# Layer 1's second norm moved by chunks into the attention scan, and the final combine moved to diagonal products

### Which function is being tuned?

```python
x  = x + ga * attn(layernorm(x) * (1 + ca) + sa)     # layer 1: a scan over 8 chunks of 64 tokens
h  = layernorm(x) * (1 + cb) + sb                    # the second norm
logits = h @ Wg                                      # 8 experts
vals, idx = top_k(softmax(logits), 2); w = vals / (sum(vals) + 1e-9)
pos = cumsum(one_hot(idx)) - 1 + counts; keep = pos < 256
out = sum over experts e: (w * keep)[:, e] * (gelu(h @ W1[e] + b1[e]) @ W2[e] + b2[e])
x  = x + gb * out
```

### Which lines change?

The second norm goes by chunks of four tiles: chunk c's statistics, root, scaling and modulation are placed in later turns of the scan, in new small tiles, and its rows are stored by one transfer per chunk. The chunks' turns and logits follow the scan's last products. The last four steps are reordered and alternate between two PSUM banks and two SBUF buffers. One barrier is left out. In the last stage TensorE multiplies the returned rows with diagonal matrices of the weights (made by VectorE between the experts) and sums both results in PSUM; VectorE gates and adds to x. Layer 1's expert weights W1 load once the last x is added, W2 behind the last chunk's store.

```diff
 # SyncE
-            sp.dma_start(w1s ...); for bp: wait h_ready; store a quarter of xc to h_dram[1]; w2s
+            def store_rows(c):
+                sp.wait_ge(h_ready, c + 1)
+                sp.dma_start(h_dram[1].rearrange("(b t p) c -> p b t c", b=BP, p=P)[:, :, c, :], second_rows(c)[0]).then_inc(h_stored[0], 16)
+            for c in range(NC - 1):
+                store_rows(c)
+            sp.wait_ge(x_added, T)
...
+            store_rows(NC - 1)
 # GpSimd
-            add_shift(1, SB)
+            def second_scale(c):
+                rows, scale, shift = second_rows(c)
+                pool.wait_ge(n2_normed, BP + c + 1)
+                pool.tensor_tensor(rows, rows, scale, ALU.mult).then_inc(n2_scaled, 1)
+            def second_shift(c):
...
+                pool.tensor_tensor(rows, rows, shift, ALU.add).then_inc(h_ready, 1)
+                if (c := group_of(i, -11, 0, NC - 4)) is not None:
+                    second_scale(c)
+                if (c := group_of(i, -13, 0, NC - 4)) is not None:
+                    second_shift(c)
 # ScalarE
-            normalise()
-            out_of_turn()
+            def second_norm(c):
+                act.wait_ge(n2_rated, BP + c + 1)
+                act.wait_ge(pe_pv, min(4 * c + 4, TU))
...
+                for bp in range(BP):
+                    t = bp * NC + c
+                    last = act.activation(hT[:, t * P:(t + 1) * P], x_sb[:, t * C:(t + 1) * C], ACT.Identity,
+                                          scale=n2_rstd[c % 2][:, bp:bp + 1], bias=n2_bias[c % 2][:, bp:bp + 1])
+                last.then_inc(n2_normed, 1)
+                if (c := group_of(i, -9, 0, NC - 3)) is not None:
+                    second_root(c)
+                if (c := group_of(i, -10, 0, NC - 3)) is not None:
+                    second_norm(c)
 # VectorE
-            layer_norm(1, CB)
+                if (c := group_of(i, -8, 0, NC - 3)) is not None:
+                    second_rate(c)
+                if (c := group_of(i, -5, 0, NC - 2)) is not None:
+                    second_measure(c)
 # TensorE, behind the last full turn
-            for t in range(TU, T): states_q(t); y_of(t)
-            turn_and_gate(wg1)
+            y_of(TU - 1); states_q(TU); grad_in(TU - 1); y_of(TU); last_logits(T - 1); grad_out(TU - 1)
+            states_q(TU + 1); states_q(TU + 2); second_turn(0); y_of(TU + 1); states_q(TU + 3)
+            second_turn(1); y_of(TU + 2); y_of(TU + 3); second_turn(2); second_logits(0)
+            for c in range(3, NC):
+                second_turn(c)
+                second_logits(c - 2)
 # the last stage
-            ScalarE: back1 second rows * wk; VectorE: first * wk, + second, * gate; GpSimd: x += back1
+            VectorE, between the experts:
+                dve.tensor_tensor(weights[n]..., over_t(ident[:, :], NC), wk[...]..., ALU.mult)
+            TensorE:
+            for bp in range(BP):
+                pe.wait_ge(y_in[bp], 32)
+                for t in range(NC):
+                    for k in range(2):
+                        at = (2 * bp + k) * W8 + t * C
+                        mm = pe.matmul(ps[bp][:, t * C:(t + 1) * C], weights[k * BP + bp][:, t * P:(t + 1) * P], back1[:, at:at + C],
+                                       start=(k == 0), stop=(k == 1))
+                mm.then_inc(y_sum, 1)
+            VectorE: back1 = ps[bp] * gate; x += back1
```

More of the change, by code:

```diff
@@ L147, in program @@
         t_exp_f = route[:, 864:904]
+        wg1 = route[:, 992:1000]
         w1s = view(24064, E * F1)
@@ L166, in program @@
         back1 = view(0, 2 * BP * W8)
+        weights = [view(at, W8) for at in (8192, 9216, 10240, 11264, 12288, 13312, 28160, 29184)]
         h_dram = [nc.dram_tensor(f"h_rows{f}", (B * L, C), F32, kind="Internal").ap() for f in range(2)]
@@ L175, in program @@
         group_stats, group_mv, group_rstd, group_bias = (small[:, a:b] for a, b in ((0, 24), (24, 32), (32, 36), (36, 40)))
+        n2_stats, n2_mv, n2_rstd, n2_bias = ([route[:, 904 + 40 * u + a:904 + 40 * u + b] for u in range(2)]
+                                             for a, b in ((0, 24), (24, 32), (32, 36), (36, 40)))
+        hq = view(6144, T * P)
         qk = [view(2048 * u, 2048) for u in range(2)]
@@ L184, in program @@
         oT, w_outT = view(13312, 1024), view(14336, 1024)
+        last_oT = oT, w_outT
         zs_at, eye_at = 15360, 23488
@@ L210, in program @@
         mod_mm, mod_out, cols_set = sem("mod_mm"), sem("mod_out"), sem("cols_set")
-        ln_scaled, h_ready = sem("ln_scaled"), sem("h_ready")
+        h_ready = sem("h_ready")
+        n2_measured, n2_var, n2_std, n2_rated, n2_normed, n2_scaled, n2_turned, n2_out = (
+            x[1] for x in (fr_measured, fr_var, fr_std, fr_rates, fr_normed, fr_normed_too, fr_turned, fr_hT))
         a0_exp, a0_par, a0_sq, a0_up, a0_rms, a0_rec, a0_scaled, a0_scan, a0_spread, a0_y, a0_gates, a0_shifted, a0_added = (
@@ L231, in program @@
         slots_in = [sem(f"slots_in{e}") for e in range(AHEAD)]
-        y_zeroed, y_sum, y_second, x_final = (
-            sem(n) for n in ("y_zeroed", "y_sum", "y_second", "x_final"))
+        y_zeroed, y_sum, weights_made, x_final = (
+            sem(n) for n in ("y_zeroed", "y_sum", "weights_made", "x_final"))
         y_scattered = [sem(f"y_scattered{u}") for u in range(2)]
@@ L283, in y_bank, with o_bank, oT_buffer @@
             n = t - TU
-            return ps[1][:, 0:C] if n < 0 else ps[2 - n // 2][:, n % 2 * 512:n % 2 * 512 + C]
+            return ps[1][:, 0:C] if n < 0 else ps[2][:, n % 2 * 512:n % 2 * 512 + C]
+        def o_bank(t):
+            return ps[0] if t < TU else ps[(t + 1) % 2]
+        def oT_buffer(t):
+            return oT if t < TU else last_oT[t % 2]
         def group_of(i, ahead, first, n=NC):
@@ L291, in group_tiles, with second_rows @@
             return back[c % 2].rearrange("p (b c) -> p b c", c=C), x3, mod[0][:, :].rearrange("p (b j c) -> p b j c", j=6, c=C)[:, :, GB, :]
+        def second_rows(c):
+            rows = hT[:, 0:T * P].rearrange("p (b t c) -> p b t c", b=BP, t=NC)[:, :, c, :]
+            m = mod[1][:, :].rearrange("p (b j c) -> p b j c", j=6, c=C)
+            return rows, m[:, :, CB, :], m[:, :, SB, :]
         def apart(eng):
@@ L387, in _ @@
             finish(sp, 3)
+            sp.dma_start(wg1, A["L1_ffn_Wg"]).then_inc(gw, 16)
             sp.wait_ge(x_added, 1)
@@ L400, in _ @@
             sp.dma_start(w1s.rearrange("c (e f) -> c e f", e=E), A["L1_ffn_W1"].rearrange("e c f -> c e f")).then_inc(f1_b, 16)
[L401 to L404, removed]
+            store_rows(NC - 1)
             sp.dma_start(w2s.rearrange("r (e j c) -> r e j c", e=E, j=4),
                          A["L1_ffn_W2"].rearrange("e (j r) c -> r e j c", r=P)).then_inc(f1_b, 16)
+            finish(sp, 4)
             finish(sp, 5)
-            finish(sp, 6)
             for bp in range(BP):
@@ L420, in _ @@
                              ).then_inc(out_sem, 16)
-            finish(sp, 7)
+            finish(sp, 6)
             sp.wait_ge(out_sem, 16 * B)
@@ L467, in _ @@
             finish(pool, 1)
[L469 to L472, removed]
             def rows_of(table, n):
@@ L561, in group_add @@
                 pool.tensor_tensor(x3, x3, b3, ALU.add).then_inc(group_taken, 1)
+            def second_scale(c):
[3 more added lines that the diff above has]
+            def second_shift(c):
+                rows, scale, shift = second_rows(c)
+                pool.wait_ge(n2_scaled, BP + c + 1)
+                pool.tensor_tensor(rows, rows, shift, ALU.add).then_inc(h_ready, 1)
             for i in range(-1, TU - 1):
@@ L583, in _ @@
                     scale_v(i)
+                if (c := group_of(i, -11, 0, NC - 4)) is not None:
+                    second_scale(c)
+                if (c := group_of(i, -13, 0, NC - 4)) is not None:
+                    second_shift(c)
+            second_scale(NC - 4)
             scale_k(TU - 1)
+            second_shift(NC - 4)
             normalise_p(TU, 0, pq_norm)
             decay_in(TU - 1)
+            scale_v(TU - 1)
+            make_g(TU - 1)
             decay_out(TU - 1)
-            make_g(TU - 1)
-            scale_v(TU - 1)
             normalise_p(TU, 1, pk_norm)
@@ L592, in _ @@
             normalise_p(TU + 1, 0, pq_norm)
+            second_scale(NC - 3)
             add_y(TU)
+            normalise_p(TU + 1, 1, pk_norm)
+            second_shift(NC - 3)
             add_y(TU + 1)
-            normalise_p(TU + 1, 1, pk_norm)
             add_y(TU + 2)
+            second_scale(NC - 2)
             add_y(TU + 3)
+            second_shift(NC - 2)
+            second_scale(NC - 1)
+            second_shift(NC - 1)
             finish(pool, 4)
-            add_shift(1, SB)
-            finish(pool, 5)
-            pool.wait_ge(h_stored[0], 96)
+            pool.wait_ge(h_stored[0], 32 + 16 * NC)
             def fetch_rows(e):
@@ L627, in _ @@
                 pool.wait_ge(y_scattered[u], 16 * E)
```

(198 more changed lines are left out.)

24 lines of the change are left out of this document (1 added, 23 removed).

### Where does the old version spend its time?

How to read it: one execution, slowest core, us unless ns; L and a number is a source line. 1 busy time by engine, 2 the same in 40 slices (tenths; PEclk the granted TensorE clock), 3 DMA queues, 4 the chain that set the end, 5 groups by cost and what they waited for, 6 DMA issues and landing times. The chain is left out here.

```text
span 925.8 us, 33607 instructions
## 1 busy us (share of the span) xinstructions
PE 698.2 (75%) x14509; PEld 629.5 (68%) x14511; DVE 684.1 (74%) x1053; ACT 470.9 (51%) x662; POOL 558.7 (60%) x404
## 2 busy tenths in 40 slices
PE   4367539926889999999999999999999870804910
PEld 2146428826879999889989988988998760803910
DVE  3787655537869999889988998989898837393226
ACT  5466214415747766666775775775665424201422
POOL 3011057434678899889798888768878741204624
PEclk9676659977989999999999999999999995555965
DMA  7731143411060000000000000000000004501155
GB/s 189 233 75 55 46 93 83 79 52 32 6 186 6 10 6 7 10 6 6 10 6 6 4 4 4 3 4 4 3 4 4 3 3 137 159 0 29 46 152 137
DMA packets 67530, 43.99 MB, mean 48 GB/s; under 512 B 21936, under 2 KB 62144, under 8 KB 67264
## 3 DMA queue, kind: packets, MB, share of 16 engines
q1 hardware_dynamic: 64064, 35.11, 14.2%
q0 software_dynamic: 3328, 6.82, 3.3%
HBM read 27.76 MB, written 14.16 MB: 45 GB/s over the span
## 5 line engine op out<-in xcount | busy, mean ns | idle before, releaser
L1778 PE MATMUL psum<-hT,w_qkv 128*128 128x128 f32 x1408 | 172.6, 279 | 2.1 <-DVE arena L1283 1.6
L1778 PEld LDWEIGHTS psum<-hT,w_qkv 128*128 128x128 f32 x1408 | 163.3, 193 | 5.2 <-DVE arena L1283 1.8
L541 POOL TENSOR_TENSOR arena<-arena,small 128x1024 f32<-128x1024 f32 x56 | 106.0, 1915 | 51.9 <-DVE small L1296 51.9
L520 POOL TENSOR_TENSOR arena<-arena 128x1024 f32<-128x1024 f32 x56 | 106.7, 1906 | 21.8 <-ACT arena L855 21.6
L506 POOL TENSOR_TENSOR arena<-arena 128x1024 f32<-128x1024 f32 x56 | 106.6, 1904 | 0.0
L1289 DVE TENSOR_REDUCE small<-arena 128x16 f32<-128x1024 f32 x60 | 73.2, 1220 | 12.0 <-ACT arena L844 9.6
L545 POOL TENSOR_TENSOR arena<-arena 128x1024 f32<-128x1024 f32 x28 | 65.8, 2352 | 20.0 <-DVE arena L1316 20.0
L1277 DVE TENSOR_REDUCE small<-psum 128x16 f32<-128x1024 f32 x60 | 72.8, 1215 | 2.9 <-PE psum L1878 2.9
L824 ACT ACTIVATE arena<-psum 128x1024 f32<-128x1024 f32 x28 | 28.7, 1026 | 85.4 <-PE psum L1778 85.4
L1283 DVE TENSOR_TENSOR arena<-psum,small 128x1024 f32<-128x1024 f32 x60 | 70.5, 1216 | 0.1
L1811 PE MATMUL psum<-arena 64*128 64x64 f32 x1344 | 62.5, 231 | 10.2 <-issue 8.7
(11 more groups left out here) (317 smaller groups left out, 1614.6 us busy)
## 6 DMA issues: line engine op xcount, KB each, us to landing
h_rows<-arena SPq DMA_DIRECT2D x8, 512.0 KB, 3.3
y_rows<-hT SPq DMA_DIRECT2D x8, 512.0 KB, 6.7
arena<-y_rows SPq DMA_DIRECT2D x8, 512.0 KB, 7.2
o_rows<-arena SPq DMA_DIRECT2D x10, 256.0 KB, 2.4
x_sb<-in_L_attn_u SPq DMA_DIRECT2D x8, 256.0 KB, 4.6
arena<-in_W_inT SPq DMA_DIRECT2D x16, 128.0 KB
arena<-in_W_out SPq DMA_DIRECT2D x64, 32.0 KB
arena<-in_L_ffn_W SPq DMA_DIRECT2D x1, 2048.0 KB, 10.2
```

The lines of the kernel that those rows point to most:

```text
L520: pool.tensor_tensor(x3, x3, lr[:, tile_of(t) * 32 + k * H:tile_of(t) * 32 + k * H + H].unsqueeze(2).to_broadcast([P, H, D]), ALU.mult).th ...
L541: pool.tensor_tensor(z4, z4, r3.unsqueeze(3).to_broadcast([P, 8, 2, CH]), ALU.mult).then_inc(done, 1)
L1778: mm = pe.matmul(ps[bank][:, p * P:(p + 1) * P], w_qkv[:, j * HD + p * P:j * HD + (p + 1) * P], hT[:, at:at + P], start=True, stop=True)
```

### How fast was the old version?

| | us |
|---|---|
| median of three runs | 920.94 |
| profiled execution: its own time | 927.5 |
| profiled execution: its span in the trace | 925.8 |
| PE busy, share of span | 698.2, 75% |
| DVE busy, share of span | 684.1, 74% |
| POOL busy, share of span | 558.7, 60% |
| ACT busy, share of span | 470.9, 51% |

### What was expected?

The largest cost was taken to be the 42.4 us wait behind the scan, afterwards set by TensorE's remaining turns and logits. Gap, last steps, last stage and scan charge: 920.9 - 30 - 1 - 1 + 3.5 = 892.5 us, between 885 and 901.

### Did it help?

Run time went down by 3.8%.

The changed kernel takes 887.61 us (median of four runs, 884.35 to 890.38) against 921.57 us in the same series: a ratio of 0.962, 95% interval 0.9579 to 0.966: 34 us less by the medians, 3.8% less by the ratio. One execution of the kernel before, in the last experiment's series, fell in a slow state at 2290.12 us and is left out of the ratio there.

The account below looks back on a forecast made before the run.

Parts of the forecast that it names:

- The gap: Last addition into x to logits' copy: 42.4 us falls to about 12, set by TensorE's remaining turns and logits; 30 gained.
- The charge on the scan: Chunked norm inside the scan, VectorE and TensorE with little slack: 0.6 us for each of six chunks, 3.5 us lost.
- The danger named as the strongest: Chunks' work on the scan's path, 7 us for each of seven, last products at half clock: about 948 us; slower 0.02.
- The last steps in a new order: The scan's reordered last steps may give 1 us more.
- The last stage: Diagonal products end about 21 us after first rows land, gate and addition add 2.5: 23.5 against 24.7, gain 1 us.
- The diagonals fit between the experts: VectorE's making of the diagonal matrices between the experts fits there; no time was charged for it.

Follow-up runs that it names:

- the last experiment: The changed kernel with its last stage put back, but the last addition to x on VectorE in place of GpSimd: 886.63 us, ratio 0.9582.

### Why was the prediction right, and where it was not?

The prediction was 892.5 us, between 885 and 901, and the kernel takes 887.6. The main cause was named and holds: behind the scan 42.4 us passed between the last addition into x and the copy of the logits, with the norm of all 32 tiles, their turns and logits in a row, and 14.7 us pass now. That is 27.7 us of the 37.3 by which the two profiled executions differ. With the same chunked norm put behind the scan the stretch took 28.9 us and the kernel 902.1 us. So 14.2 us come from doing seven chunks during the scan, and 13.5 us from the form alone: no barrier, four tiles instead of 32 before the first scaling, and modulation, turn (transposition on TensorE) and logits of different chunks side by side. No run took these three apart.

**The gap, 30 us expected, 27.7 found.** That TensorE's remaining turns and logits would be the limit, and not the last chunk's own chain, was right: with the logits of seven chunks multiplied twice the stretch grew by 10.3 us, and TensorE was busy for 24.93 of its 24.97 us. Its size was put at 12 us, as six turns and eight chunks' logits at full clock, and is 14.7. The work was less: five turns and a little over seven chunks' logits. But TensorE ran at half clock from 762.6 us to the end of the stretch, where a chunk's logits take 1.71 us in place of 0.96 and its turn 1.09 in place of 0.63. With the full-clock times of these rows the stretch would have taken about 10.5 us (an estimate), so the half clock, which this term left out, cost about 4 us.

**The charge on the scan, 3.5 us expected, none found in the full turns.** This step failed. It counted 0.6 us for each of six chunks because VectorE and TensorE are nearly full. The 26 turns up to the 27th addition took 465.8 us with the norm in them, 466.5 us with the norm taken out, and 467.8 us before. Over all seven traces they took 463.4 to 467.8 us, so the 2.0 us between before and after are not more than their spread. These turns hold the whole norm of four chunks: a busy share near nine tenths on VectorE still had room for about 2 us of work once in four turns, and so had ScalarE and GpSimd. Which chain of waits sets the length of a turn, no run shows. The danger named as the strongest, 7 us a chunk on the scan's path and some 948 us in all, did not come either, except that the last products did run at half clock.

**The last steps in a new order, 1 us expected, 1.3 found, and more behind it.** The steps from the 27th addition to the last took 40.2 us before, 38.9 in the changed kernel's profiled execution, and 36.0 to 37.2 us in four traces of kernels with the same scan and last steps. With the norm taken out they took 35.7 us. The changed kernel's execution had a stretch at half clock there, from 745.5 to 752.4 us, which the four did not have; before had one too, from 740.4 to 743.8 us. So at full clock the steps gain 3.0 to 4.2 us on the one trace of before, some of it the clock's, and the norm of the last chunks costs them 0.3 to 1.5 us. That the profiled pair gave 1.3 us, close to the 1 us expected, is luck.

**The last stage, 1 us expected, 6.1 found.** This term was the most mis-sized: the 64 products took 16.0 us, not 21. The clock was assumed to come back 10 us after the first product, as at the start of the experts; it came back after 3.1 us, which is worth about 3.5 us. And 16 products were priced at 3.9 us at full clock, from an expert's row; here they took 3.58 us, four times, which is 1.3 us more. What the new stage is better than is another matter, and the prediction did not ask why the old one was slow. With the old stage in place and only GpSimd's addition moved to VectorE, the stage took 21.0 us in place of 24.7: VectorE's sum had stood at 3.25 us beside GpSimd's addition and needs 1.23 us alone. The Trainium skill, "SBUF — State Buffer", section "SBUF: two separate sides", says that GpSimd, where it reads SBUF, and a VectorE operation with two inputs in SBUF take one pair of ports by an exclusive lock for a whole instruction. The traces agree: the addition starts 0.86 us ahead of the sum, takes 3.01 us in all (2.34 us alone; VectorE's weighting pass is under way for its first 0.8 us), and the sum ends 1.10 us after it, about the time that it needs alone.

**The diagonals fit between the experts: half right.** The experts' products take as long as before, 36.3 us against 36.4 from the first to the last. But a matrix made beside an indirect transfer stretches its issue on GpSimd from 1.0 to as much as 1.9 us, and GpSimd's issues run almost without a pause there. In the changed kernel the last scatter ended 5.5 us after the last product of the experts, before 4.3. With the matrices made later no issue was stretched. Among traces in which the clock came back equally late in the experts (10.2 to 10.7 us after their first product), the stretch of gathers and scatters took 46.1 and 46.2 us with the matrices and 44.5 and 44.7 us without: they cost 1.5 us. That leaves 4.6 of the 6.1 us. The totals do not separate it: with the old last stage the kernel took 889.4 us, 1.8 us more than the changed one by the medians and 4 us by the ratios, with intervals that overlap. The old stage with only the addition moved to VectorE took 886.6 us, which cannot be told from the changed kernel.

The forecast gain was 28.4 us (its terms add up to 28.5); 37.3 us were found between the profiled executions and 34.0 between the medians. Between the traces the errors are 5.5 us in the scan, 5.1 in the last stage and 0.3 in the last steps to the one side, 2.3 in the gap and 1.5 between the experts to the other; 1.7 us lie ahead of anything that was changed.

What stays open: why the clock fell behind the scan while TensorE was at work. In the changed kernel it fell at 762.6 us, with TensorE busy for 1.81 of the 2 us before 762. With the logits multiplied twice it fell at 760.9 us though TensorE had no pause; most of its time went to logits, whose products have 8 columns. In all five traces with the norm in the scan it fell 3.3 to 4.0 us behind the last addition and 0.6 to 1.3 us behind the issue of W1's load (in the changed kernel the DMA share goes from 0.51 to 0.82 there). With the norm behind the scan it fell after 3.0 us, before that load and with TensorE idle for 3.8 us; in the kernel before it fell after 4.0 us, with TensorE idle for 4.8 us. No run moved the load by itself, put other products there or tried to hold the clock up. Nor was the new order of the last steps run by itself, without the chunks.

### What carries over to other kernels?

Work that stands in a row behind a full loop is worth moving into the loop in pieces even where every engine there looks busy: here the norm of four chunks in the full turns cost nothing measurable, and that of three more, mostly in the last steps, at most 1.5 us where the clock stayed up. Look then for the engine that inherits the queue, and double a cost of its to see whether it is the end: 28 products added to TensorE's tail made the stretch 10.3 us longer. Before giving work to another engine, look at a pass that takes longer in one place than in another (3.25 against 1.23 us): taking away its neighbour brought more than half of the gain of the larger rewrite.

### What did the runs show of the hardware?

- A VectorE operation on four elements per partition took 0.16 us alone and 1.27 us beside GpSimd's pass over 512 (with the norm behind the scan, each of several chunks). The operation reads two tiles. A reciprocal of the same four elements, which reads one, took 0.15 us beside the same kind of pass, so it is not every small operation that waits.
- The granted clock of TensorE came back from half (1.2 GHz) to full (2.4 GHz) at very different distances from the first product after a pause: 2.9, 3.1, 4.0 and 5.9 us in the last stage of four kernels that have the same products there, and 4.2 to 10.7 us at the start of the experts, where TensorE has pauses. The Trainium skill, "TensorE: Matmul & The Clock Gate", section "What's actually happening", says that one kernel runs different numbers of its first matmuls at half clock from run to run; the traces here, one of each kernel, spread too, by 3.0 us in the last stage.
- The granted clock also fell while TensorE was at work. In the changed kernel's windows from 746 to 752 us it is 0.50 with TensorE busy for 5.85 of 6 us. A window with 0.42 of 2 us busy lies ahead of it (742 to 744 us), but with the matrices made later that window had 0.15 us busy and the clock stayed at 1.00. With the logits multiplied twice it fell with no pause at all (window, its length, busy us of PE, PEld, DVE, ACT and POOL with their instructions, clock, DMA share, GB/s):

```profile
758.00:760.00 2.00, 2.00 (x21) 2.00 (x20) 0.34 (x2) 1.99 (x6) 0.46 (x1) 1.00 0.30 86
760.00:762.00 2.00, 2.00 (x16) 2.00 (x16) 0.00 (x0) 1.48 (x4) 1.44 (x2) 0.71 0.82 232
762.00:764.00 2.00, 2.00 (x12) 2.00 (x11) 0.00 (x0) 0.00 (x0) 1.09 (x1) 0.50 0.88 142
```

- VectorE also holds up GpSimd's issue of an indirect transfer: a multiplication of two SBUF tiles of 128x1024 (1.22 us) beside it made six of 32 issues take 1.35 to 1.90 us in place of 1.0; with these multiplications moved away none took over 1.05 us.
